# A gated attention stack: the last step of an alignment wave moved to VectorE, its slot norms and its first steps rescheduled

**Trace summary.** The page is one execution under the profiler, slowest core; times in us unless marked ns, Lnnn a source line. Parts: engine busy times, 40 slices in busy tenths (PEclk is TensorE's granted clock), DMA queues, the critical chain, the costliest instruction groups (busy, mean ns, idle before and its releaser), DMA issues.

```text
span 289.2 us, 4063 instructions
## 1 busy us (share of the span) xinstructions
PE 224.0 (77%) x1230; PEld 135.5 (47%) x1230; DVE 192.0 (66%) x926; ACT 143.5 (50%) x299; POOL 34.6 (12%) x35
## 2 busy tenths in 40 slices
PE   7799989787786680000039999999999999999995
PEld 7555648444443240000029994533444795455554
DVE  7597887999999968888887977941121645221125
ACT  5677867575675370000041847785547164454330
POOL 7699840000001000000000000000000000000000
PEclk9999995999999997555559999999999999999999
DMA  6999808000000008000000000000000000430001
GB/s 142 222 214 222 211 10 275 15 3 0 0 1 1 0 3 290 0 1 0 1 0 0 3 2 0 0 2 0 0 0 3 0 2 1 121 137 0 0 0 34
DMA packets 19204, 13.86 MB, mean 48 GB/s; under 512 B 1893, under 2 KB 17006, under 8 KB 19182
## 3 DMA queue, kind: packets, MB, share of 16 engines
q1 hardware_dynamic: 19182, 13.60, 18.6%
HBM read 13.35 MB, written 0.24 MB: 47 GB/s over the span
## 4 chain that ended last, share of the span: by engine, by line
PE 50%; DVE 37%; SPq 6%; issue 4%; DMA 2%; ACT 1%; DVEq 0%
DVE region_w L1179 9%; PE ps L981 7%; PE ps L991 7%; DVE xsq_s L1200 6%; PE ps L870 5%; PE ps L881 5%; SPq L383 5%; DVE xsq_s L1194 4%; PE ps L801 4%; DVE xsq_s L1193 4%; DVE region_w L1171 3%; DVE region_x L1174 3%; DVE region_x L1163 2%; DMA ctx_n<-in_ctx_dram 2%; PE ps L699 2%
## 5 line engine op out<-in xcount | busy, mean ns | idle before, releaser
L790 PE MATMUL ps<-keys_x,ones 128*100 128x344 f32 x4 | 2.6, 802 | 41.3 <-ACT keys_x L587 41.3
L656 ACT ACTIVATE region_x<-ps,b_t 128x448 f32<-128x448 f32 x32 | 19.8, 633 | 21.5 <-PE ps L981 19.2
L466 POOL TENSOR_TENSOR region_x<-ctx_n 100x1280 f32<-100x1280 f32 x12 | 27.8, 2320 | 5.7 <-DVE bb_n L1107 3.7
L639 ACT ACTIVATE region_x<-ps,d_inv 128x512 f32<-128x512 f32 x32 | 19.3, 687 | 13.4 <-PE ps L870 13.4
L1179 DVE TENSOR_TENSOR_SCAN region_w<-region_x,region_w 128x100 f32<-128x100 f32 x50 | 21.3, 426 | 3.6 <-ACT region_w L557 1.3
L1321 DVE SCALAR_TENSOR_TENSOR region_d<-ps,b_t,region_d 128x448 f32<-128x448 f32 x7 | 4.7, 683 | 28.1 <-PE ps L991 22.5
L1200 DVE CUSTOM_DVE_ANT_0 xsq_s<-xsq_s,region_x 128x101 f32<-128x101 f32 x70 | 18.6, 265 | 5.9 <-ACT region_x L574 2.0
L981 PE MATMUL ps<-xt_s,region_x 128*128 128x448 f32 x56 | 22.3, 541 | 0.0
L991 PE MATMUL ps<-region_x,region_w 128*128 128x448 f32 x56 | 22.2, 539 | 0.0
L563 ACT ACTIVATE region_x<-region_x,tiny 128x500 bf16<-128x500 bf16 (+2 forms) x15 | 10.3, 684 | 22.3 <-DVE region_x L1163 22.3
L587 ACT ACTIVATE keys_x<-keys,lane_sel 128x43 f32<-128x43 f32 x8 | 1.9, 316 | 38.9 <-DVE keys L1200 38.9
(11 more groups left out here) (194 smaller groups left out, 478.3 us busy)
## 6 DMA issues: line engine op xcount, KB each, us to landing
ctx_n<-in_ctx_dram SPq DMA_DIRECT2D x24, 240.0 KB
region_x<-in_L_ffn_W_dram SPq DMA_DIRECT2D x1, 2048.0 KB, 9.3
region_d<-wt_rows SPq DMA_DIRECT2D x8, 224.0 KB, 4.9
w_s<-in_L_ffn_w_dram SPq DMA_DIRECT2D x2, 256.0 KB, 4.3
ctx_n<-in_ctx_dram SPq DMA_DIRECT2D x24, 10.0 KB
se_n<-n_L_ffn_slot_embeds_dram SPq DMA_DIRECT2D x1, 256.0 KB, 6.0
x_s<-in_x_dram SPq DMA_DIRECT2D x2, 112.0 KB
out_dram<-x_s SPq DMA_DIRECT2D x4, 56.0 KB
```

Of the source, the lines that this page charges most:

```text
L466: g.tensor_tensor(squares[0:N, u % 2, :, :, :], rows, rows, ALU.mult).then_inc(sq_up, 1)
L639: a.activation(h_s[:, n % NHR, :], bank(H_BANKS[n % 4]), ACT.Gelu, scale=d_inv[:, k, 2 * t + h:2 * t + h + 1]).then_inc(h_up, 1)
L656: a.activation(tokens(ht_s[:, e % 2, q, :]), bank(hidden_bank(n))[:, 0:B * S].rearrange("p (b s) -> p b s", b=B), ACT.Gelu, bias=b1_t[:, n ...
```

**Timings so far.**

- time, median of 3 runs: 290.94 us (290.82 to 291.04)
- the profiled execution: 291.17 us, span 289.2 us
- TensorE (PE) busy, share of the span: 77%
- VectorE (DVE): 66%
- ScalarE (ACT): 50%
- GpSimd (POOL): 12%
- the chain that ended last, by engine: PE 50%, DVE 37%, DMA queue on SyncE 6%
- wave scans on that chain, L1179: 9% of the span

**Computes.**

```python
def _align_one(small, large):                 # small: context, large: tokens
    D = _pairwise_euclidean(small, large)     # sqrt(max(aa + bb - 2ab, 0))
    R = _dtw_cost(D)                          # r = d + min(up, left, diag)
    i_idx, j_idx, valid = _backtrack(R, T_small, T_large)
    contrib = small[i_idx] * valid[:, None]
    return zeros((T_large, d)).at[j_idx].add(contrib)
...
x = x + tanh(g_xattn[0]) * align(ctx_1024, layernorm(x))
x = x + tanh(g_ffn[0]) * soft_slots(layernorm(x), gamma_x, gamma_slot, slot_embeds, w1, w2)
x = x + tanh(g_xattn[1]) * linear_attention(layernorm(x), ctx_1024, W, b)
x = x + tanh(g_ffn[1]) * top2_experts(layernorm(x), W1, b1, W2, b2, gate_w, gate_b, temperature)
```

**Modification.** The slot embeddings are loaded after all context units. Their squares are summed by ScalarE in the wave, their norms are finished by VectorE in steps 4 and 5 of the walk, and they are scaled and transposed behind that. The distances of wave steps 0 to 4 are made after the eighth context unit's products, those of steps 5 to 9 at the end of the context stage, and step 0 of the wave is issued before the last products are stored. The buffer of the squares moves, so that the own-side copy moves behind the products. The last five steps are split four and one instead of three and two. The four take the way through TensorE and ScalarE; the last step's exit test is made by VectorE from a difference and a comparison, and its weight from that and one pair of matmuls. Groups are signed, tested and weighed one turn of the loop earlier.

```diff
@@ -62,14 +62,20 @@
...
-    DSPANS = [(0, 1), (1, DG)] + [(n, n + DG) for n in range(DG, STEPS, DG)]
+    DSPANS = [(n, n + DG) for n in range(0, STEPS, DG)]
+    EARLY = 2
+    EARLY_AT = 7
+    assert DG * EARLY <= 2 * TC and DG <= TC
     ND = len(DSPANS)
 
-    SPANS = [(DG * n, DG * n + DG) for n in range(STEPS // DG - 1)] + [(STEPS - DG, STEPS - 2), (STEPS - 2, STEPS)]
+    SPANS = [(DG * n, DG * n + DG) for n in range(STEPS // DG - 1)] + [(STEPS - DG, STEPS - 1), (STEPS - 1, STEPS)]
     NSP = len(SPANS)
     SMALL_AT = 2
+    SLOTS_AT = 7
+    NORMS_AT = 4
     EXIT = 16384.0
     TIE = 2.0 ** -60
+    AWAY = -32768.0
...
@@ -94,7 +100,7 @@
...
-        squares = region_x[:, 3536:3536 + 4 * TC * D].rearrange("p (r h c d) -> p r h c d", r=2, h=2, d=D)
+        squares = region_x[:, 0:4 * TC * D].rearrange("p (r h c d) -> p r h c d", r=2, h=2, d=D)
...
@@ -140,6 +146,7 @@
...
+        last_gap = xsq_s[:, 4 * R:4 * R + N]
...
@@ -355,8 +366,9 @@
...
-        SIGN_LAG, EXIT_LAG, WEIGH_LAG = 4, 5, 6
+        SIGN_LAG, EXIT_LAG, WEIGH_LAG = 3, 4, 5
         Z_BANKS, W_BANKS = (3, 4), (6, 7)
...
@@ -383,9 +395,8 @@
...
-                if u == 5:
-                    sp.dma_start(se_n[:, :, :], slot_embeds.rearrange("e t d -> (e t) d").rearrange("(k p) d -> p k d", p=P))\
-                       .then_inc(se_in, 16)
+            sp.dma_start(se_n[:, :, :], slot_embeds.rearrange("e t d -> (e t) d").rearrange("(k p) d -> p k d", p=P))\
...
@@ -524,6 +536,15 @@
...
+            def distances(n, at):
+
+                act.wait_ge(dist_ps, n + 1)
+                s0, s1 = DSPANS[n]
+                rows = cost[:, 1 + s0:1 + s1, 1:R]
+                a.activation(rows, spread(at, s1 - s0), ACT.Relu).then_inc(relu_up, 1)
+                act.wait_ge(relu_up, n + 1)
+                a.activation(rows, rows, ACT.Sqrt).then_inc(dist_up, 1)
+
...
@@ -533,7 +554,43 @@
...
-                if u == 8:
+                if u == EARLY_AT + 2:
+                    distances(0, 7)
+                if u == UN:
+                    distances(1, 7)
+
+            for n in range(WEIGH_LAG + NSP):
+                if EARLY <= n < ND:
...
+                    if m == NSP - 1:
+                        act.wait_ge(sign_up, NSP)
+                        a.activation(up_r[:, ring(s0), :], side_r[:, ring(s0), :], ACT.Relu, scale=-TIE).then_inc(tie_up, 1)
+                if 0 <= n - EXIT_LAG < NSP - 1:
+                    m = n - EXIT_LAG
...
+                if 0 <= n - WEIGH_LAG < NSP - 1:
+                    m = n - WEIGH_LAG
+                    s0, s1 = SPANS[m]
+                    act.wait_ge(weigh_ps, m + 1)
+                    if m == 0:
+                        act.wait_ge(aa_pool, UN)
+                    a.activation(move_w[:, s0:s1, 1:R], spread(W_BANKS[m % 2], s1 - s0),
+                                 ACT.Copy, bias=-EXIT).then_inc(weigh_up, 1)
...
+                if n == SLOTS_AT:
...
@@ -541,46 +598,12 @@
...
-                if u == 11:
-                    act.wait_ge(se_inv, 1)
-                    for k in range(KS):
-                        a.activation(se_n[:, k, :], se_n[:, k, :], ACT.Copy, scale=se_r[:, k:k + 1]).then_inc(se_up, 1)
-
...
-
-                    act.wait_ge(small_ps, 2)
-                    a.activation(se_t[:, :], bank(5), ACT.Copy, scale=gam_s[:, 0:1]).then_inc(small_up, 1)
+
+            act.wait_ge(se_inv, 1)
+            for k in range(KS):
+                a.activation(se_n[:, k, :], se_n[:, k, :], ACT.Copy, scale=se_r[:, k:k + 1]).then_inc(se_up, 1)
+            act.wait_ge(small_ps, 2)
+            a.activation(se_t[:, :], bank(5), ACT.Copy, scale=gam_s[:, 0:1]).then_inc(small_up, 1)
...
@@ -714,15 +737,28 @@
...
+                pe.wait_ge(relu_up, EARLY)
...
+
+            def slots_by_feature():
+
                 pe.wait_ge(se_up, KS)
                 pe.wait_ge(prod_up, 2 * UN)
                 for k in range(KS):
                     last = T.transpose(bank(5)[:, k * P:(k + 1) * P], se_n[:, k, :], ident[:, :])
                 last.then_inc(small_ps, 1)
+
+            def step_rows(n, at):
+
+                s0, s1 = DSPANS[n]
+                pe.wait_ge(prod_up, min(2 * UN, 2 * PAIRS * (n + 1)))
+                for s in range(s0, s1):
+                    last = T.transpose(bank(at)[:, (s - s0) * N:(s - s0 + 1) * N], prod[0:N, :, s],
+                                       ident[0:N, 0:N])
+                last.then_inc(dist_ps, 1)
...
@@ -736,6 +772,11 @@
                     products(u - 1)
                 if u >= 2:
                     turned(u - 2)
+                if u == EARLY_AT:
+                    step_rows(0, 7)
+                if u == UN + 1:
+                    pe.wait_ge(relu_up, 1)
+                    step_rows(1, 7)
 
             pe.wait_ge(prod_up, 2 * UN)
 
@@ -767,23 +808,30 @@
...
+            def last_weights():
+
+                pe.wait_ge(exit_up, NSP - 2)
+                T.matmul(bank(LAST_BANK)[:, 0:N], scaled_i[:, 0, :], ramp[:, :], start=True, stop=False)
+                pe.wait_ge(sign_up, NSP)
+                T.matmul(bank(LAST_BANK)[:, 0:N], scaled_i[:, 3, :], side_r[:, ring(STEPS - 1), :],
+                         start=False, stop=True).then_inc(last_ps, 1)
+
             pe.wait_ge(scaled_i_up, 6)
             for n in range(WEIGH_LAG + NSP):
-                if n < ND:
-                    if n >= 3:
+                if EARLY <= n < ND:
+                    if n >= EARLY + 3:
                         pe.wait_ge(relu_up, n - 2)
-                    s0, s1 = DSPANS[n]
-                    for s in range(s0, s1):
-                        last = T.transpose(bank(n % 3)[:, (s - s0) * N:(s - s0 + 1) * N], prod[0:N, :, s],
-                                           ident[0:N, 0:N])
-                    last.then_inc(dist_ps, 1)
+                    step_rows(n, n % 3)
                 if n == SMALL_AT:
                     weights_by_feature()
-                if 0 <= n - EXIT_LAG < NSP:
+                if 0 <= n - EXIT_LAG < NSP - 1:
                     exits(n - EXIT_LAG)
-                if 0 <= n - WEIGH_LAG < NSP:
+                if n - EXIT_LAG == NSP - 2:
+                    last_weights()
+                if 0 <= n - WEIGH_LAG < NSP - 1:
                     weighed(n - WEIGH_LAG)
 
+            slots_by_feature()
...
@@ -1107,8 +1155,6 @@
...
-            v.tensor_copy(move_w[:, :, 0:1], hop[:, None, 0:1].to_broadcast([P, STEPS, 1])).then_inc(own_side, 1)
...
@@ -1134,21 +1180,15 @@
...
+            def slot_norms():
+
+                dve.wait_ge(se_root, 1)
+                mark(v.tensor_scalar(se_r[:, :], se_r[:, :], RMS_EPS / D ** 0.5, None, ALU.max))
+
             def slot_scales():
 
-                dve.wait_ge(se_root, 1)
-                link(v.tensor_scalar(se_r[:, :], se_r[:, :], RMS_EPS / D ** 0.5, None, ALU.max))
+                dve.wait_ge(dve_c, done[0])
                 v.reciprocal(se_r[:, :], se_r[:, :]).then_inc(se_inv, 1)
-
-            dve.wait_ge(dve_c, done[0])
-            dve.wait_ge(pads, 3)
-            for u in range(UN + 2):
-                if u >= 2:
-                    store_products(u - 2)
-                if u < UN:
-                    add_squares(u)
-                if u == 10:
-                    slot_scales()
...
@@ -1163,12 +1203,15 @@
...
-            dve.wait_ge(prod_ps, UN)
-            for s in range(STEPS):
+            def wave_step(s):
+
                 if s >= 1:
                     dve.wait_ge(wave_r, s)
 
                 v.stream_shuffle(cost[:, s + 1, 0:1], cost[:, s, N:R], from_above)
+                if s == STEPS - 1:
+                    ring_free(s)
+                    side(s)
                 if s % DG == 0 and s >= 3 * DG:
                     dve.wait_ge(exit_ps, s // DG - 2)
                 v.tensor_tensor(least(s, s + 1)[:, 0, :], cost[:, s, 1:R], cost[:, s, 0:N], ALU.min).then_inc(wave_m, 1)
@@ -1178,9 +1221,30 @@
                 dve.wait_ge(wave_m, s + 1)
                 v.tensor_tensor_scan(cost[:, s + 1, 1:R], least(s, s + 1)[:, 0, :], cost[:, s + 1, 1:R],
                                      cost[:, s + 1, 0:1], ALU.min, ALU.add).then_inc(wave_r, 1)
-                ring_free(s)
-                side(s)
+                if s < STEPS - 1:
+                    ring_free(s)
+                    side(s)
+
+            dve.wait_ge(dve_c, done[0])
+            dve.wait_ge(pads, 3)
+            for u in range(UN + 2):
+                if u >= 2:
+                    store_products(u - 2)
+                if u < UN:
+                    add_squares(u)
+                if u == UN:
+                    dve.wait_ge(prod_ps, UN)
+                    wave_step(0)
+            v.tensor_copy(move_w[:, :, 0:1], hop[:, None, 0:1].to_broadcast([P, STEPS, 1])).then_inc(own_side, 1)
+            for s in range(1, STEPS):
+                wave_step(s)
             dve.wait_ge(exit_ps, (STEPS - 2 * DG) // DG)
+            dve.wait_ge(wave_r, STEPS)
```

(72 more changed lines are left out.)

**Estimate beforehand.** The prediction had TensorE back to back in the context stage and the scans at VectorE's own pace. Context 0, wave start -1.7, walk's entry -0.2, norms +0.3 gave -1.6 us: 289.3 us, range 288.3 to 290.4.

**Outcome.** Run time went down by 0.71%.

The change takes 288.85 us (288.61 to 288.89, 4 runs) against 290.88 us before: a ratio of 0.9929, 95% interval 0.9912 to 0.9946, or 2.0 us less. Measured a second time, it took 289.16 us against 291.02: 0.9937, 0.9915 to 0.9959, 1.86 us less.

A forecast was written before the change was run, and what follows sets the result against it.

The forecast's parts named there:

- The main cause: Start of the wave: first ten steps' distances ready early, step 0 partly in VectorE's idle time; minus 1.7 us.
- Both waits for ScalarE: Start of the wave: VectorE waits 0.91 us for distances before the first scan and 0.35 us before the second.
- the second scan: Start of the wave: second scan put near 44.5 us instead of 46.19, minus 1.7 us.
- The context stage: TensorE runs back to back there; removed wait and added early transposes give net about zero.
- the removed wait: Context stage: loading slot embeddings last removes TensorE's 0.63 us wait for context and its re-entry, some 0.8 us.
- the five early transposes: Context stage: five early distance transposes enter TensorE's stream and cost 0.8 to 1.0 us.
- The walk's entry: From the last scan to the walk's second reduction: 0.2 us of gain expected, not one.
- the side difference ahead of the last scan: End of the wave: the last scan comes 0.16 us later because the side difference precedes it.
- The second reduction: Walk's entry: it waits for the four-step group, whose products TensorE and ScalarE finish about 3.1 us after the scan.
- The slot norms in the walk: Slot norms moved inside the walk give back 0.3 us.

**Why the prediction was right, and which of its steps were off.**

**The outcome.** Forecast were 289.3 us and a range of 288.3 to 290.4; measured were 288.85 and, in a second measurement, 289.16. The sum forecast was -1.6 us, the two measured differences are -2.0 and -1.86. The main cause was right. That the total came so near owes something to luck, as errors in its terms cancelled.

**The main cause was named rightly: the wave starts earlier.** With the early distances and the early first step alone the kernel took 289.75 us against 291.02 on one chip, 1.27 of the whole change's 1.86 us; in the trace of that kernel, from the seventh context unit to the second scan, it is 1.03. With everything but them it took 290.45 us against 291.0. The runs don't separate the distances from the first step. In the trace of the whole change, the second scan started 3.13 us after the last products before and 1.23 us after them with the change. Both waits for ScalarE ahead of the first two scans, 0.91 and 0.35 us, are gone, and they don't come back later in the wave. The prediction put the second scan near 44.5 us; in the execution whose first context units came as in the kernel before (fourth unit at 15.96 and 15.97 us) it stood at 44.16, 2.03 us earlier than the 46.19 of before.

**The context stage: right that TensorE sets it, but the last sum came 0.52 us earlier where no change was forecast.** The prediction let the removed wait and the five early transposes cancel. The wait was worth about what it said: the seventh unit started 24.41 - 21.07 = 3.34 us behind the sixth before, and 23.46 - 20.96 = 2.50 in the change. The transposes cost 0.65 us in TensorE's stream and not 0.8 to 1.0. That leaves 0.19 us of gain. TensorE began its last unit 0.36 us earlier: of the rest, 0.11 us had arisen by the sixth unit (21.07 and 20.96), ahead of the slots' load, so it is a difference between the two executions, and 0.06 us behind the seventh.

VectorE's last sum gained 0.16 us more, from the slot norms. In the kernel before they stood ahead of its products:

```profile
36.97 1.02 PE L685 MATMUL ps<-ident,ctx_n 100*128 100x100 f32 x10
...
39.15 0.43 DVE L1140 TENSOR_SCALAR se_r<-se_r 128x4 f32<-128x4 f32 x1
...
40.42 1.48 DVE L1116 TENSOR_REDUCE aa_n<-region_x 100x10 f32<-100x1280 f32 x1
```

The sum started 40.42 - 36.97 = 3.45 us behind TensorE's last unit, and 3.29 in the change. The norms' mere presence is not what cost this: with the slots' whole treatment put back and the early distances kept, the same first operation took 0.16 us and the sum came 3.29 us behind. Why it took 0.43 us before is not shown. That kernel, with the slots put back, took 289.83 us.

A theory made afterwards from the first profile, that GpSimd's squares set the end of this stage, fell for the executions seen. With the early distances undone GpSimd was done at 39.04 us and the sum began at 39.66, and in all seven profiles of the change or of parts of it, the sum began 3.28 or 3.29 us after TensorE's last unit, wherever that lay between 35.88 and 37.64 us. GpSimd is close behind, though. In five of the seven its twelve squares are one unbroken row that ends between 39.04 and 39.13 us, and the last sum needs the last of them; the earliest sums began at 39.17 and 39.23, so little was left there for a faster TensorE to gain. By an estimate this is why undoing the early distances cost 1.3 to 1.6 us although it gives TensorE its 0.65 us back. From the sum to the second scan it is 45.31 - 39.66 = 5.65 us without them and 43.50 - 39.23 = 4.27 with them, 1.38 more, and the 0.65 us can hardly be used: in the change's first profile the last unit would then start at 35.95 - 0.65 = 35.30 us and the sum, 3.28 us later, at 38.58, before GpSimd is done. No run tests this.

**The walk's entry: forecast a gain of 0.2 us, measured a loss of about 0.15.** The scans' own pace lost 0.21 us between the second and the last (59.30 us before, 59.51 in the change), of which 0.16 is the side difference ahead of the last scan, as forecast. The second reduction stood 3.42 us behind the last scan, against 3.48 before, where the prediction had about 3.1. The prediction missed the order of the work on ScalarE and TensorE. TensorE finished the four-step group's exit product at 103.90 + 0.33 = 104.23 us, but ScalarE took it up only at 104.65, behind the last step's sign at 104.05 and its tie at 104.45. Those in turn stood behind an earlier group's exit and weights, from 103.11. On TensorE the last step's own product waited 0.21 us for that sign and stood at 104.48 ahead of an earlier group's weights, at 104.53. ScalarE then waited 0.23 us for those and copied them from 105.37, ahead of the four-step group's, which the second reduction needed. With the last five steps put back to three and two, the kernel took 288.64 us: moving the last step to VectorE brings nothing measurable.

**The slot norms in the walk: forecast 0.3 us, measured nothing.** From the second reduction to the product that follows the walk it was 156.90 - 108.97 = 47.93 us before and 154.37 - 106.42 = 47.95 in the change. The timeline of the changed kernel's walk shows why; the middle row is the norms' maximum.

```profile
108.15 0.26 DVE L1258 TENSOR_SCALAR xsq_s<-key,keys 128x100 f32<-128x100 f32 x1
108.33 0.16 DVE L1186 TENSOR_SCALAR se_r<-se_r 128x4 f32<-128x4 f32 x1
108.45 0.27 DVE L1274 CUSTOM_DVE_ANT_0 xsq_s<-xsq_s,region_x 128x101 f32<-128x101 f32 x1
```

The reduction starts 0.30 us after its comparison, as in the steps without a norm (107.77 after 107.47): the short operation fits into the time that the reduction waits for the comparison's result. The Trainium skill, "Perfetto Trace Analysis", section "Optimizing Scalar/DVE Operations", says that the write-acknowledgement half of an instruction's profiled latency overlaps with the next instruction. The trace agrees: the norm starts 0.18 us into a comparison recorded with 0.26 us.

**The sum, in the two executions that start alike.** Last sum of squares -0.52, from there to the second scan -1.51, wave +0.21, entry -0.06, walk 0: -1.88 us, beside -1.86 in the times. The misses of the context (-0.5), the start (+0.2), the entry (+0.35) and the norms (-0.3) largely cancelled: the total missed by 0.28 us, less than most of its parts.

**What to carry to other kernels.**

Where a chain of short dependent steps on one engine follows a bulk stage, give its first steps their inputs during that stage and put the first step into the engine's last wait there; here that gave 1.27 us for 0.65 us of extra TensorE time. A step moved to another engine need not shorten anything while the next one still comes through the old queues in order: here the wait of 1.97 us was cut to 0.99 and 0.17, and the second reduction stood only 0.06 us nearer to the last scan. Before two profiles are subtracted, line them up on an event that lies ahead of the change.

**What the runs showed of the hardware that was not expected.**

Executions of this program differ before the change acts. The fourth context unit started between 15.09 and 16.37 us in eight profiles. In two executions of the same changed kernel it was 15.21 and 15.96 us, because the context arrived otherwise (TensorE waited 0.46 and 0.36 us for it in one, 1.01 and 0.64 in the other). That is more than a third of the gain.

In one profile, that with the early distances undone, TensorE's clock was granted at 0.60 from 11 to 13 us and 0.55 from 13 to 15, so mostly at the lower of its two levels, 1.2 of 2.4 GHz, after a stretch in which TensorE was busy 0.86 of 2 us while it waited for context:

```profile
9.00:11.00 2.00, 0.86 (x10) 1.00 1.22 243
11.00:13.00 2.00, 2.00 (x9) 0.60 1.23 230
13.00:15.00 2.00, 2.00 (x14) 0.55 1.23 224
```

These rows of the windows view are stretch, length, TensorE's busy time and count, granted clock, DMA share and rate. Ten context transposes took 1.93 us there and 1.08 in the kernel before, whose TensorE was busy the same 0.86 us from 9 to 11 us and kept 1.00.

The first 32 matmuls on record, 128 x 128 and the same in every kernel here, took 5.20 to 6.40 us in the six profiles that hold all 32. The Trainium skill, "TensorE: Matmul & The Clock Gate", section "What's actually happening", says that how many matmuls are slow at a kernel's start varies from run to run. The traces agree in that this time varies, though the granted clock is recorded at 1.00 there in all eight profiles. The fall after 11 us came later, and no other profile shows it in that stretch.
